# Two middle stages of a four-stage graph and expert kernel in one pass of 32 sequences

### Which function is being tuned?

```python
x = x + gnn0(_layernorm(x), adj)   # layer norm, adj @ h @ W_rel + h @ W_root, relu
x = x + ffn0(_layernorm(x))        # two of 8 experts for each sequence, exact gelu, layer norm with gamma, beta
x = x + gnn1(_layernorm(x), adj)   # adj @ (x theta) * norm, gated with x W_h by a sigmoid of x W_t, elu
x = x + ffn1(_layernorm(x))        # two of 8 experts for each token, silu(x w1) * (x w3), w2
```

```python
out = _layer_norm(out + x, gamma, beta)                    # end of ffn0
out = gate * f_hom + (1.0 - gate) * f_het; return elu(out) # end of gnn1
probs = softmax(flat @ router_w.T)                         # ffn1
topk_probs, topk_idx = top_k(probs, 2)
h = silu(h1) * h3; y = einsum('neh,ech->nec', h, w2)
```

### Which lines change?

Stages two and three become one pass: each tick takes one sequence through a step of stage two and others through steps of stage three, 40 ticks in all. `exp` is done on four sequences at a time for the first 28. Stage two's outer layer norm needs no mean: W2 and b2 are centred once (W2 goes to DRAM centred), so that only a variance and a factor are left. Stage three's last layer norm is not written to the payload: the rows hold the plain `X`, w1, w3 and the router's weights are centred, and the factor `rstd` is a fifth extra column, applied to the logits, inside silu and in the product after it. Blocks stay at 16 and 16 sequences. The cut diff:

```diff
-    ROW = D + 4
+    ROW = D + 5
-        M_Z, M_ZT, M_P, M_PR, M_HOM, M_O, M_X3, M_ST3, M_Z3, M_Z3T, M_LG, M_LGC = 1, 2, 3, 4, 5, 6, 7, LAG_ST3, 9, 10, 11, 12
-        START2 = (0, 2 * HB + M_X3 - 1)
-        START3 = (START2[0] + HB, START2[1] + HB)
-        TICKS = START3[1] + HB + LAG4
-        ROUTING = START3[0] + HB + LAG4 - 1
-        ROUTED = ROUTING + 5
+        L_Y, L_SUM, L_X2, L_ZT, L_PR, L_HOM, L_O = 1, 1, 2, 3, 4, 4, 5
+        GROUP = 4
+        ALONE = (B - L_O) // GROUP * GROUP
+        TICKS = groups[-1] + 3
+        ROUTING = x3_tick[FIRST - 1] + 2
+        ROUTED = ROUTING + 6
...
 @@ sync
+            sp.wait_ge(w2_cen, E)
+            sp.dma_start(W2_dram.rearrange("e p f -> p e f"), wflat.rearrange("p (e f) -> p e f", e=E)).then_inc(w2_out, 16)
             def load_slots(n, u):
                 reused(sp, e_gate, n, 4, per=2)
                 reused(sp, e_xt, n, 4)
+                reused(sp, e_hh, n, 4)
...
 @@ gpsimd
             for t in range(TICKS):
-                over_halves(ffn0, gnn1, t)
+                if 0 <= t - L_SUM < B:
+                    with_b2(t - L_SUM)
+                    with_beta(t - L_SUM)
+                if any(stats_at(t)):
+                    pow_of_rows(t)
+                if 0 <= t - L_X2 < B:
+                    normalise(t, t - L_X2)
+                if 0 <= t - L_SUM < B:
+                    pow_of_sum(t - L_SUM)
                 if t >= ROUTED:
-                    for j in range((t - ROUTED) * NTB // (TICKS - ROUTED), (t - ROUTED + 1) * NTB // (TICKS - ROUTED)):
+                    for j in range((t - ROUTED) * NTB[0] // (TICKS - ROUTED), (t - ROUTED + 1) * NTB[0] // (TICKS - ROUTED)):
                         dispatch(j)
...
 @@ scalar
-                        last = act.activation(yb[:, v, t], yb[:, v, t], ACT.Identity, scale=q[:, v, 0, t:t + 1], bias=nb[:, v, t:t + 1])
-                        last = act.activation(rows_sb[:, m * T + t, 0:D], X[:, m * T + t], ACT.Identity, scale=rstd[:, at, 1, t:t + 1], bias=nbc[:, at, 1, t:t + 1])
+            def exp_of(first, count):
+                act.wait_ge(c_mn, first + count)
+                e = mn[:, first % NM:first % NM + count].rearrange("p a t c -> p (a t c)")
+                act.activation(e, e, ACT.Exp).then_inc(c_exp, 1)
...
-                    act.activation(sg[:, v % 2], ps[1 + v % 2][:, 0:H], ACT.Silu).then_inc(e_silu, 1)
+                    act.activation(sg[:, v % 2], ps[1 + v % 2][:, 0:H], ACT.Silu, scale=XS[:, v, D + 4:D + 5]).then_inc(e_silu, 1)
...
 @@ vector
+                dve.tensor_reduce(w2m[:, e % 2], W2s[:, e], AX.X, ALU.add).then_inc(w2_sum, 1)
+                dve.scalar_tensor_tensor(W2s[:, e], w2m[:, e % 2].unsqueeze(2).to_broadcast([P, FC, D]), -1.0 / D, W2s[:, e], ALU.mult, ALU.add).then_inc(w2_cen, 1)
...
-                    dve.tensor_tensor(yb[:, w], yb[:, w], fgam[:].unsqueeze(1).to_broadcast([P, T, D]), ALU.mult).then_inc(f_gm, 1)
+                    for i in range(T):
+                        last = dve.scalar_tensor_tensor(yb[:, w, i], yb[:, w, i], q[:, k % 4, 0, i:i + 1], fgam[:], ALU.mult, ALU.mult)
...
-                    dve.tensor_tensor(hh[:, v % 2, 0:H], ps[3 + v % 2][:, 0:H], sg[:, v % 2], ALU.mult).then_inc(e_hh, 1)
+                    dve.scalar_tensor_tensor(hh[:, v % 2, 0:H], ps[3 + v % 2][:, 0:H], XS[:, v, D + 4:D + 5], sg[:, v % 2], ALU.mult, ALU.mult).then_inc(e_hh, 1)
...
 @@ tensor
             for t in range(TICKS):
-                over_halves(ffn0, gnn1, t)
+                if 0 <= t - L_Y < B:
+                    answers(t - L_Y)
+                for one in turns_at[t]:
+                    turn_rows(*one)
+                if t == ROUTING + 4:
+                    ranks(0)
+                if t < B:
+                    experts(t)
+                if 0 <= t - L_HOM < B:
+                    gather(t - L_HOM)
+                if 0 <= t - L_ZT < B:
+                    project(t - L_ZT)
+                if t - 1 in x3_at:
+                    logits(x3_at[t - 1])
+                for i in centred_at(t):
+                    centre(i)
             ranks(1)
```

More of the change, by code:

```diff
@@ L79, in build @@
     BLOCKS = 2
-    NTB = NT // BLOCKS
-    NGB = NTB * K + E
-    NG = BLOCKS * NGB
-    ROW = D + 4
+    FIRST = 16
+    of_b = [(0, FIRST), (FIRST, B)]
+    NTB = [(end - start) * T for start, end in of_b]
+    NGB = [n * K + E for n in NTB]
+    G0 = [0, NGB[0]]
+    NG = sum(NGB)
+    ROW = D + 5
     NOWHERE = 1.0e6
@@ L256, in build @@
         hhT = in_yb(2, HC, P)
-        v_ = [in_xp(NTB) for _ in range(8)]
+        v_of = [[f[:, 0:n] for f in fields] for fields in [[in_xp(max(NTB)) for _ in range(8)]] for n in NTB]
         cnt = [in_xp(E) for _ in range(6)]
@@ L356, in build @@
-        GIVEN = NG - 2 * NTB
+        L_Y, L_SUM, L_X2, L_ZT, L_PR, L_HOM, L_O = 1, 1, 2, 3, 4, 4, 5
+        GROUP = 4
+        ALONE = (B - L_O) // GROUP * GROUP
+        LAST_GELU = B - 1
+        exp_at, x3_at = {}, {}
+        for first in range(0, ALONE, GROUP):
+            exp_at[first + GROUP - 1 + L_O + 1] = [(first, GROUP)]
+            for m in range(first, first + GROUP):
+                x3_at[m + GROUP + L_O + 1] = [m]
+        exp_at[LAST_GELU + 1] = [(ALONE, GROUP)]
+        for m in range(ALONE + GROUP, B):
+            exp_at[m + L_O] = [(m, 1)]
@@ new lines, in build @@
+        after = max(x3_at) + 1
+        assert after > LAST_GELU + 1
+        for m in range(ALONE, B, 2):
+            pair = [m, m + 1]
+            ready = max(after, min(t for t, ops in exp_at.items() for f, c in ops if f <= m + 1 < f + c) + 1)
+            x3_at[ready] = pair
+            after = ready + 1
+        x3_tick = {m: t for t, ms in x3_at.items() for m in ms}
+        exp_count = {m: 1 + sum(len(ops) for u, ops in exp_at.items() if u < t) for t, ops in exp_at.items() for f, c in ops for m in range(f, f + c)}
@@ new lines, in build @@
+        groups = sorted(x3_at)
+        TICKS = groups[-1] + 3
+        turns = []
+        for t in range(TICKS):
+            zs = [t - L_ZT] if 0 <= t - L_ZT < B else [None]
+            xs = x3_at.get(t - 1, [])
+            for i in range(max(len(xs), 1)):
+                one = (zs[i] if i < 1 else None, xs[i] if i < len(xs) else None)
+                if one != (None, None):
+                    turns.append((t,) + one)
+        turns_at = {t: [(i, z, xm) for i, (u, z, xm) in enumerate(turns) if u == t] for t in range(TICKS)}
@@ new lines, in build, with centred_at, stats_at @@
+        turn_of_z = {z: i for i, (u, z, xm) in enumerate(turns) if z is not None}
+        turn_of_x = {xm: i for i, (u, z, xm) in enumerate(turns) if xm is not None}
+        ROUTING = x3_tick[FIRST - 1] + 2
+        ROUTED = ROUTING + 6
+        PADS = [4, 8]
+        def centred_at(t):
+            n = t - B - 2
+            return range(max(n * 3, 0), min(n * 3 + 3, 2 * E)) if n >= 0 else ()
+        def stats_at(t):
+            return ([t - L_X2] if 0 <= t - L_X2 < B else []), x3_at.get(t, [])
@@ L358, in build, with ranks_at, lg_done @@
+        def ranks_at(b):
+            n = SR[b]
+            return ps[7][:, 0:n], (ps[7][:, n:2 * n] if 2 * n <= S * T else ps[6][:, 0:n])
+        stats_before = [sum(1 for u in range(t) if any(stats_at(u))) for t in range(TICKS + 1)]
+        lg_before = {t: sum(1 for u in groups if u + 1 < t) for t in range(TICKS + 2)}
+        def lg_done(m):
+            return lg_before[x3_tick[m] + 1] + 1
+        GIVEN = NG - 2 * NTB[0]
         N_XT, N_H, N_MUL, N_HT, N_Y, N_SC = 1, 2, 3, 4, 5, 6
@@ L385, in load @@
                     load_raw(n // 2 - 2)
+                if isinstance(n, int) and n == 19:
+                    for e in range(E):
+                        sp.dma_start(W2s[:, e], W2[e].rearrange("(c p) d -> p c d", p=P)).then_inc(w2_in, 16)
                 m = n - L_STORE
@@ L435, in load_pad @@
             def load_pad(block, part):
-                first = (block * NGB + part * (NGB // 4)) * P
-                sp.dma_start(slots_dram[first:first + NGB // 4 * P].rearrange("(g p) c -> p g c", p=P),
-                             pad_row[:].unsqueeze(1).to_broadcast([P, NGB // 4, ROW])).then_inc(d_pad[block], 16)
+                n = NGB[block] // PADS[block]
+                first = (G0[block] + part * n) * P
+                sp.dma_start(slots_dram[first:first + n * P].rearrange("(g p) c -> p g c", p=P),
+                             pad_row[:].unsqueeze(1).to_broadcast([P, n, ROW])).then_inc(d_pad[block], 16)
             sp.wait_ge(pad_out, 4)
[L441 to L460, removed]
+            sp.wait_ge(w2_out, 16)
+            pads = [(0, i) for i in range(PADS[0])] + [(1, i) for i in range(PADS[1])]
+            for n in range(4):
+                load_experts(n)
+            for u in range(4):
+                sp.wait_ge(at_out[u], 16 * (B // 4))
+            for n in range(B):
+                load_adjT(n)
+                if n + 4 < B:
+                    load_experts(n + 4)
```

(246 more changed lines are left out.)

472 lines of the change are left out of this document (138 added, 334 removed).

### What did one profiled run look like?

The page is one execution under the profiler, slowest core; times in us unless marked ns, Lnnn a source line. Parts: engine busy times, 40 slices in busy tenths (PEclk is TensorE's granted clock), DMA queues, the critical chain, the costliest instruction groups (busy, mean ns, idle before and its releaser), DMA issues.

```text
span 860.2 us, 20564 instructions
## 1 busy us (share of the span) xinstructions
PE 703.4 (82%) x4302; PEld 574.7 (67%) x4303; DVE 519.3 (60%) x2643; ACT 473.3 (55%) x1268; POOL 543.3 (63%) x791
## 2 busy tenths in 40 slices
PE   4999988995878979456773399999999999999960
PEld 3888877994566968324553288776677787878750
DVE  4878742668877499637665654444444555655625
ACT  2576776884666866456662055444445555555540
POOL 6999963667864445887577367777775444444440
PEclk9999997997998989878995599999999999999995
DMA  6986613750973234039211122222222233333318
GB/s 198 283 271 195 185 67 111 216 165 1 227 205 103 91 106 142 26 100 267 72 57 42 48 74 78 80 79 78 73 79 61 60 104 100 91 114 93 94 50 287
DMA packets 116033, 102.69 MB, mean 119 GB/s; under 512 B 13278, under 2 KB 98531, under 8 KB 115976
## 3 DMA queue, kind: packets, MB, share of 16 engines
q1 hardware_dynamic: 105064, 82.89, 34.8%
q0 software_dynamic: 8736, 17.08, 6.0%
q10 hardware_dynamic: 2176, 2.10, 0.7%
HBM read 62.64 MB, written 40.42 MB: 120 GB/s over the span
## 4 chain that ended last, share of the span: by engine, by line
PE 48%; POOL 19%; DVE 15%; issue 9%; DMA 4%; ACT 3%; SPq 1%; ACTq 0%; POOLq 0%; DVEq 0%
PE PS L1481 10%; PE PS L1503 8%; PE PS L1504 8%; POOL slots_dram L586 5%; PE PS L1495 4%; PE PS L1387 4%; PE PS L1436 4%; PE PS L1399 3%; POOL q L533 3%; POOL xx L546 3%; POOL rstd L551 2%; POOL y_dram L631 2%; DVE AJ L1146 2%; DMA y_dram<-W2b,scatter_i 2%; PE PS L1488 2%
## 5 line engine op out<-in xcount | busy, mean ns | idle before, releaser
L631 POOL DMA_INDIRECT y_dram<-W2b,scatter_i x144 | 143.6, 997 | 126.9 <-ACT W2b L822 111.3
L1218 DVE TENSOR_TENSOR xb<-PS,W2b 128x341 f32<-128x341 f32 x144 | 74.2, 515 | 137.5 <-ACT W2b L814 136.6
L586 POOL DMA_INDIRECT slots_dram<-rows_sb,slot_i x128 | 126.6, 989 | 43.6 <-issue 33.6
L1481 PEld LDWEIGHTS PS<-w2T,yb 128*128 128x128 f32 (+1 forms) x864 | 112.3, 190 | 50.9 <-issue 43.8
L1481 PE MATMUL PS<-w2T,yb 128*128 (+1 forms) x864 | 124.4, 280 | 7.7 <-ACT yb L828 7.5
L814 ACT ACTIVATE W2b<-PS 128x341 f32<-128x341 f32 x144 | 65.7, 456 | 102.4 <-PE PS L1504 102.1
L1503 PE MATMUL PS<-w1T,W2b 128*128 x288 | 107.8, 456 | 0.0
L1504 PE MATMUL PS<-w3T,W2b 128*128 x288 | 107.3, 455 | 0.0
L822 ACT ACTIVATE W2b<-PS,gate 128x128 f32<-128x128 f32 x144 | 53.0, 368 | 88.0 <-PE PS L1481 64.7
L1504 PEld LDWEIGHTS PS<-w3T,W2b 128*128 128x128 f32 x288 | 55.3, 192 | 28.3 <-issue 0.9
L1495 PE MATMUL PS<-ident,xb 128*128 128x128 f32 x432 | 70.5, 272 | 0.0
(11 more groups left out here) (260 smaller groups left out, 1599.4 us busy)
## 6 DMA issues: line engine op xcount, KB each, us to landing
slots_dram<-pad_row SPq DMA_DIRECT2D x8, 1188.0 KB, 9.9
W2b<-slots_dram SPq DMA_DIRECT2D x144, 66.0 KB
AJ<-in_adj SPq DMA_DIRECT2D x32, 256.0 KB, 3.2
adjT_dram<-AT SPq DMA_DIRECT2D x32, 256.0 KB, 3.1
W1b<-in_L_ffn_W SPq DMA_DIRECT2D x64, 128.0 KB, 2.2
W2b<-in_L_ffn_W SPq DMA_DIRECT2D x64, 128.0 KB, 2.4
AT<-adjT_dram SPq DMA_DIRECT2D x32, 256.0 KB, 3.2
X<-in_x SPq DMA_DIRECT2D x32, 128.0 KB, 3.8
```

The costliest lines, as they stand in the source:

```text
L586: gp.indirect_dma_start(slots_dram, bass.IndirectOffsetOnAxis(ap=slot_i[:, j, k:k + 1].bitcast(mybir.dt.uint32), axis=0), rows_sb[:, j], N ...
L631: gp.indirect_dma_start(y_dram, bass.IndirectOffsetOnAxis(ap=scatter_i[:, m:m + 1].bitcast(mybir.dt.uint32), axis=0), YS[:, v], None, boun ...
L1218: dve.tensor_tensor(hh[:, v % 2, 0:H], ps[3 + v % 2][:, 0:H], sg[:, v % 2], ALU.mult).then_inc(e_hh, 1)
L1481: last = pe.matmul(ps[6 + v % 2][:, 0:D], hhT[0:h, v % 2, c], w2T[0:h, bass.ds(e_of_y, 1), c].rearrange("p o d -> p (o d)"), start=(c == 0 ...
```

### How fast was the old version?

| | |
|---|---|
| time, median of 3 | 864.43 us (861.87 to 865.8) |
| profiled execution, time | 862.26 us |
| its span | 860.2 us |
| TensorE busy | 703.4 us (82%) |
| VectorE busy | 519.3 us (60%) |
| ScalarE busy | 473.3 us (55%) |
| GpSimd busy | 543.3 us (63%) |
| mean granted TensorE clock | 0.918 |
| first expert matmul of stage two | 142.7 us |
| first expert matmul of stage four | 489.3 us |

### Did it help?

Slower: a run takes 1.0% more time than it did.

| | before | after |
|---|---|---|
| time, median | 865.12 us | 875.18 us |
| ratio, 95% interval | | 1.0101 [1.0061, 1.0141] |
| span of the profiled execution | 860.2 us | 873.0 us |
| first expert matmul of stage two | 142.7 us | 144.9 us |
| first dispatch of block 0 | 338.9 us | 409.2 us |

The kernel became 1% slower (the two medians, of four executions each, divide to 1.0116, inside the interval). Of the 12.8 us by which the spans differ, 2.2 lie ahead of the merged pass, 8.6 between the first matmul of stage two and the first of stage four (355.0 us instead of 346.4), and 2.0 behind that. (The chain of waits enters the first matmul of stage four 0.2 us after its start, at 489.3 and 500.1 us.)

What follows compares the result with a forecast made beforehand. No engine was full before stage four, so merging fills gaps; TensorE bounds stage four. Slots known at about 398 us plus 85 us of dispatches start stage four at about 483 instead of 489; 858 us predicted, between 836 and 882.

Steps and rivals of the forecast that it cites:

- merging fills the gaps: Between first matmuls of stages two and four no engine was full; 82 light ticks become 40 heavy, full ones 8.0 us.
- known at 398 us: Merged pass: 11 light and 22 full ticks about 240 us, first block's routing 12, centring W2 3; slots known about 398.
- the "85 us": Between slots known and stage four: 32 dispatch pairs at 2.32 us, 74 us; powers 5; first gathered slots turned 6.
- a start at 483 us: First expert matmul of stage four at about 483 us instead of 489, 6 us earlier, the second block's routing hidden.
- the parts of a full tick add up to 7.6 us of TensorE: Full tick: matmul parts 6.05 us at full clock plus some 1.5 of transposes and logits; 8.0 taken for coupling.
- dropping the means costs and saves little: Full tick: normalising off ScalarE and negated means off VectorE are small, nearly paid back by split gamma product and later sum.
- The rival named for a slower outcome: Full ticks about 8.9 us through VectorE's waits for GpSimd's powers: 20 us more, about 878 us; any slowdown over 0.5%: 0.33.
- Stage four keeps its pace: Stage four, bound by TensorE, runs at the same pace as before, and the tail is unchanged.
- the later reloading of slots: Slots are reloaded only after the product reading their factor, leaving loads less time; a smaller way to slower, no size given.

### Why was the prediction wrong?

The forecast was 858 us and faster; the kernel took 875.18 us, 1.0% slower. The range of 836 to 882 us held it.

**The main cause of the slowdown** is that the 64 indirect DMAs that write the first block's rows to their slots, spread over 34 ticks before, now stand bare between the last full tick and stage four. In the changed kernel they run from 409.2 to 493.9 us, and stage four cannot start before the last has landed; TensorE works 12.9 of the 63 us ahead of it. With 32 of them left out the changed kernel took 834.2 us, 41.0 less, and stage four started 40.1 us earlier. And with nothing but this put into the kernel before, its 64 dispatches moved to the last seven ticks, it went from 864.9 to 897.4 us. Both of these were executed once each, and their differences are far beyond the spread of the kernel before (859.8 to 871.3 us). The merged pass and the rest of the change win back 22.3 of these 32.6 us, not all. Beside the ticks the dispatches had not been free either: without them 27 ticks of the kernel before took 97.6 instead of 116.4 us. But they ended there at 475.5 us, and stage four waited for the second block's routing on VectorE, done at 486.2.

**That merging fills the gaps: right.** Full ticks of 8.0 us were forecast, and the profile has 7.9, with TensorE and VectorE busy for 88% of them at full granted clock. The first block's slots were forecast to be known at 398 us; they were known at 402.0.

**The step that failed: the "85 us" from the first block's slots being known to stage four, and so a start at 483 us, 6 us earlier than before.** This was the sum of the bare dispatches, the powers among them and the first gathered slots. The term was there and mis-sized: 97.9 us were measured (402.0 to 499.9). The pair of dispatches was read as 2.32 us from a row where a power stood behind the second one; in a row of nothing but dispatches each one takes 0.96 us and 0.30 us of issue ahead of the next, 2.53 us a pair, 7 us more for 32 pairs. And the dispatches began 7.2 us after the slots were known, a delay that the sum did not have: GpSimd works in order, waited until 406.1 us for VectorE's variances of that tick, and then did a power and a normalising before the first dispatch at 409.2. With the 4 us from the pass, these turned a forecast gain of 6 us on the start into a loss of 11.

**That the parts of a full tick add up to 7.6 us of TensorE, with 0.4 us on top for coupling: right in sum, by luck.** TensorE works 7.0 us of a tick, not 7.6, and waits 0.9, not 0.4. The forecast had nothing for what held VectorE, and so hid the second cause. That was a collision: VectorE's product with gamma, 0.61 us alone, takes 1.46 us beside GpSimd's two sums. With one wait that keeps them apart the full tick took 7.35 us and the kernel 861.4 us, 13.7 less than the changed one, and 0.3% less than the kernel before (ratio 0.9968, interval 0.9947 to 0.9988). So without the collision the change is a small gain, bare dispatches and all. The Trainium skill has this in "SBUF — State Buffer", section "SBUF: two separate sides": a VectorE instruction with two SBUF inputs and a GpSimd instruction that reads SBUF share a port pair, and the one that starts first holds it to its end. The trace agrees for this pair in that the product ended only 0.16 us after GpSimd's second sum. It does not show a full stop until then: one product alone takes 0.34 us, more than those 0.16.

**That dropping the means costs and saves little: half right.** On VectorE 6.6 us a tick were forecast, and it was busy for 7.0, of which 0.85 are the collision. But the normalising of z on GpSimd went from a product and a sum to a difference and a product, and from 448 to 797 ns, twice a tick, on the loop that VectorE waits for. Written as a product and a sum again (which leaves out the sign and factor of a right result), the kernel took 866.9 us, 8.3 less.

**The rival named for a slower outcome, full ticks of 8.9 us through VectorE's waits for GpSimd: wrong in size.** The waits are there, 0.79 us a tick, but the tick was 7.9 us. That its time of 878 us came within 3 us of the measured one is luck: it kept the 85 us that fell short.

**Stage four keeps its pace: right.** 339.5 us against 338.0 from the first to the last w3 matmul. TensorE's wait of 6.7 us for the second block's first slots is new, but with it taken away, by dispatching that block beside 64 groups as before, the kernel took 874.3 us, the same: ScalarE then waited 20.1 us instead of 8.1 for results to land. Whether the later reloading of slots costs anything was not tried.

### What carries over to other kernels?

When stages are merged, look at what the old order ran beside them: an engine at 60% average load may have work that was cheap only because a long, light stretch stood next to it (here it slowed the ticks beside it by 19 us, and bare it made the stretch ahead of stage four 54 us longer). Sum that engine's work from the moment its input is known to the moment its output is needed, at the rate that it has back to back, and with what stands ahead of it in its own order. And when two engines that were seldom busy at once are now both at 60 to 90%, check in the timeline whether an instruction has grown; one wait put at the right place was worth more than the 10 us that the whole change had lost.

### What did the runs show of the hardware?

- A 128x128 product of VectorE with two SBUF inputs and a scalar took 347 ns (median) with GpSimd kept out, and 809 ns beside GpSimd's sums of two SBUF tiles.
- GpSimd's tensor_scalar on 128x128 float32 took 797 ns as (x - a) * b and 448 ns as (x * a) + b, on the same tiles, with both scalars from SBUF and their order changed with the operations. Why the two differ was not settled.
- GpSimd issues indirect DMAs of 128 rows at one per 1.26 us: 0.96 us busy and 0.30 us of issue. From the first matmul of stage four to the last dispatch it was busy or issuing for 156 of 168 us in the changed kernel and for 145 of 155 in the one before; the rest were waits for ScalarE.
